# Front and attention joined in one block, with the second query tile moved among the first score tiles

## The chip, the cores and the metric

One Trainium2 chip, all 8 cores, one launch. Every core computes 256 of the 2048 tokens from start to end and reads all weights itself. The metric is the device time of the slowest core in microseconds. TensorE (PE) multiplies, VectorE (DVE), ScalarE (ACT) and GpSimd (POOL) do the elementwise work, and SyncE (SP) issues every DMA.

## The reference, cut to what matters

```
x = x + L0_xattn(layernorm(x), ctx)     # fp8-quantised block product, no attention in it
x = x + L0_ffn(layernorm(x))            # top-2 of 8 low-rank experts on a shared W1, W2; gelu
x = x + L1_xattn(layernorm(x), ctx)     # 16 heads of 32; q, k, v rounded to 127 steps, softmax rounded to 255 steps
x = x + L1_ffn(layernorm(x))            # ternary weights, squared relu

q = x @ Wq + bq;  k, v = ctx @ Wkv + bkv     # queries: own 256 tokens; keys, values: all 2048 context rows
scale_q = max|q * hd**-0.5| / 127 per head and row;  the same for k per head and row, for v per column
attn = softmax(q_rounded @ k_rounded^T);  rounded to steps of max/255;  out = attn @ v_rounded
```

## The kernel before

The program is three `nc.Block`s: `build_front`, `build_attention`, `build_output_and_bitlinear`. Each block ends with all engines waiting for each other. Inside a block each engine runs its own list of instructions in order, and semaphores tie the lists together.

**Front, opening.** SP loads the core's first context tile, then the value weights `WV` as four DMAs of 256 KB (L347), then three more context tiles, the inputs and the rest. PE starts with `v_plain(0)` (L938), which waits for each of the four weight blocks in turn; the transpose of the weight maxima `aw` (L1031) stands behind it in PE's list. DVE's cross product, layernorm and routing chain hangs on that transpose.

**Front, loop.** An iteration f (0 to 15) handles one block of 128 hidden units of the first feed-forward layer and one tile of 128 keys. PE's list of an iteration is: adapter product of expert choice 0 (`adapter(f, 0)`, L1007 to L1009), the hidden product of the next iteration (`w1(f + 1)`), from f = 0 to 3 a value tile, the key product of the next tile (`k_product(f + 1)`, L901 to L903 into `f_kp`), `adapter(f, 1)`, the down product of the iteration before (`down(f - 1)`: the expert product L1015 into `PT2` and six products into `ACC`), and last `k_transpose(f)` (L981), which turns the rounded key steps and waits for DVE's `k_steps(f)`. DVE's list is `k_steps(f)` (L707 to L725: bias, maximum of each head, scale, rounding, copy to bf16), from f = 0 to 3 a bias sum, the mix of the two experts (L844, L845) which waits for both gelus of ACT, the low half of its split (`f_mix_split`, L317), and in some iterations maxima (L682) or roundings (L702) of the values. ACT's list is gelu 0, the copy of the keys turned one iteration earlier (`k_copied(f - 1)`, L541), high halves of splits, gelu 1 (L619), value steps (L537), the high half of the mix (L489). The bank `KTR` is shared by the key transposes and four other results; `TURNS` fixes their order, and each waits for the copy or reduction of the one before. At f = 7, 8 and 9 these are sums of the weights, the value maxima and the value scales (L1095).

**Front, end.** After iteration 15, PE turns the key scales (L1119), does `down(15)`, then waits for DVE's masked sum `t2r` (L870 to L874) to add the adapter product `B2` (L1125). DVE adds the result to x, takes statistics, POOL the power, DVE normalises; PE turns the normalised rows (L1025) and makes the query products (L1132). DVE rounds the query tiles 0 and 1 (`head_steps`, L707 to L716, L889), PE turns them (L981 into `f_kp`), and ACT (heads 0 and 1 of each group, L642) and DVE (heads 2 and 3, L894) copy each into `query_stepsT`, which POOL had cleared (L482). SP writes the key scales to scratch (L385) and reads them back spread over all partitions, heads 0 to 4 (L395). Then comes the end of the block.

**Attention.** Eight tiles w = group of four heads x query tile (w % 2). A tile has eight units u = head x half of the keys. PE makes the scores of a unit (L1336), DVE multiplies them by the key scales and takes the maximum (`maxima`, L1283), POOL turns two maxima into a bias (L1233, L1234) and after it rounds a quarter of a 1 MB weight block to ternary (L1224, L1225), ACT takes the exponential of a head (L1254), PE turns the steps (L1356), ACT or DVE copy them (L1247, L1307), PE multiplies by the values (L1366). In PE's list the first ten score units (all of tile 0 and two of tile 1) stand ahead of the first transposes:

```
for u in range(U):
    scores(0, u)
for u in range(2):
    scores(1, u)
for w in range(NW):
    for j in range(HG):
        transposes(w, 2 * j)
```

In ACT's list a copy of tile 0's unit 0 (`copy_out`, L1247) stands between the exponentials of heads 1 and 2. SP's list in attention is: weight block 0, `Wp`, weight block 1 (L1193, L1199); then for each group of four heads the weight block 2g + 2, which waits until POOL has rounded the block two before (`wi_s`), and behind it the key scales of heads 5, 6, 7, 8 (L1205), each of which waits until its slot in a ring of five is free (`mx_s`).

## Time and the profile before

| | us |
|---|---|
| median of 3 runs | 391.33 (389.01 to 396.7) |
| the profiled execution | 390.59 |
| its span, first to last instruction of its slowest core (core 5) | 388.8 |
| spans of the eight cores | 377.3 to 388.8 |
| busy on core 5: PE, DVE, ACT, POOL | 318.4, 301.2, 216.5, 196.7 |
| mean granted clock of TensorE, core 5 | 0.939 |

All rows are of core 5. Times count from the start of its span; 1.8 us lie outside the span (390.59 - 388.8). A row of the timeline is: start, duration, engine, line, operation, output <- inputs, shapes, count, and in brackets how long the engine had been idle and what ended it. A granted clock of 1.00 is 2.4 GHz, 0.50 is 1.2 GHz.

### The profile page before, as it was taken

The numbers are of one execution on the slowest core, as the hardware profiler recorded it, in microseconds if no ns is written. First come the engines' busy times: TensorE is split into PE (matmuls) and PEld (weight loads), VectorE is DVE, ScalarE is ACT, GpSimd is POOL, SyncE is SP. The second block draws the span as 40 slices with busy tenths as digits, with TensorE's granted clock in tenths as the row PEclk, the third lists the DMA queues.
The fourth block names the chain that finished last, engine by engine and source line by source line (L and its number), as shares of the span: only waits on it lengthen the run. The fifth ranks groups of instructions, "written<-read, shape, count | busy, mean of one in ns | idle before, by whom it ended". The sixth has DMA issues, their size and how long they took to land. (4 is left out here: it accounts for less than half of the span.)

```text
span 388.8 us, 6234 instructions; the slowest of 8 cores (377.3 to 388.8 us)
## 1 busy us (share of the span) xinstructions
PE 318.4 (82%) x2223; PEld 215.4 (55%) x2223; DVE 301.2 (77%) x547; ACT 216.5 (56%) x351; POOL 196.7 (51%) x262
## 2 busy tenths in 40 slices
PE   1998798998899699799799656698688788877775
PEld 0343576876676577577687322146365566663332
DVE  0695848599955999879998546888799999957873
ACT  1274643674347554337456211369789899981561
POOL 1106595689748835347654110078756576725310
PEclk9999999999989699999899878569899999999989
DMA  6988700335537522245120092968989699200001
GB/s 122 351 283 263 226 3 0 110 109 177 175 91 259 179 68 69 67 109 136 67 69 0 13 268 80 306 212 243 291 245 275 250 286 358 64 3 1 1 0 56
DMA packets 17328, 57.21 MB, mean 147 GB/s; under 512 B 2320, under 2 KB 3088, under 8 KB 14224
## 3 DMA queue, kind: packets, MB, share of 16 engines
q1 hardware_dynamic: 17296, 56.80, 47.6%
q8 instruction: 18, 0.29, 0.3%
q14 instruction: 14, 0.11, 0.1%
HBM read 56.14 MB, written 0.66 MB: 146 GB/s over the span
## 5 line engine op out<-in xcount | busy, mean ns | idle before, releaser
L1283 DVE CUSTOM_DVE_ANT_0 d_scores<-d_ps,key_scales_bcast 128x1024 f32<-128x1024 f32 x64 | 75.9, 1218 | 7.6 <-DMA key_scales_bcast<-s_skT 5.1
L317 POOL TENSOR_TENSOR f_ffn_low<-f_ffn,f_w_high 128x512 fp32r<-128x512 f32 x32 | 46.8, 1464 | 59.4 <-ACT f_w_high L489 59.3
L1254 ACT ACTIVATE d_steps<-d_scores,d_bias,query_scales 128x2048 uint16<-128x2048 f32 x32 | 67.2, 2099 | 9.3 <-POOL d_bias L1234 9.3
L1336 PE MATMUL d_ps<-key_stepsT,query_stepsT 128*128 128x512 bf16 x128 | 43.3, 427 | 12.6 <-DVE d_max L1283 9.9
L1356 PE MATMUL d_pp<-identb,d_steps 128*128 128x128 bf16 x512 | 36.7, 224 | 7.3 <-DVE d_stepsT L1307 5.3
L1356 PEld LDWEIGHTS d_pp<-identb,d_steps 128*128 128x128 bf16 x512 | 30.4, 100 | 9.7 <-DVE d_stepsT L1307 6.7
L938 PE MATMUL f_kp<-wv,ctxT 128*128 128x512 f32 x56 | 27.4, 645 | 8.3 <-DMA wv<-in_Wkv 8.3
L489 ACT CAST f_w_high<-f_ffn 128x512 fp32r<-128x512 f32 x32 | 19.8, 619 | 21.8 <-DMA f_ffn<-in_ffn 21.2
L1233 POOL TENSOR_SCALAR d_minus_largest<-d_max,d_minus_sq 128x1 f32<-128x1 f32 x32 | 11.9, 372 | 38.6 <-DVE d_max L1283 37.8
L901 PE MATMUL f_kp<-f_wk_low_high,f_ctx_split 128*128 128x512 f32 x64 | 27.0, 422 | 3.4 <-DVE f_qk L707 3.0
L1366 PEld LDWEIGHTS d_po<-value_steps,d_stepsT 128*128 128x128 f16 x512 | 20.7, 96 | 15.0 <-DVE d_stepsT L1307 3.8
L902 PE MATMUL f_kp<-f_wk_low_high,f_ctx_split 128*128 128x512 f32 x64 | 26.0, 406 | 0.0
L903 PE MATMUL f_kp<-f_wk_low_high,f_ctx_split 128*128 128x512 f32 x64 | 25.8, 404 | 0.0
L1247 ACT COPY d_stepsT<-d_pp 128x512 uint32<-128x512 uint32 x37 | 20.9, 583 | 6.7 <-PE d_pp L1356 6.5
L938 PEld LDWEIGHTS f_kp<-wv,ctxT 128*128 128x128 f32 x56 | 11.3, 207 | 21.3 <-issue 12.5
L317 POOL TENSOR_TENSOR f_ctx_split<-ctxT,f_ctx_split 128x512 fp32r<-128x512 f32 x16 | 22.9, 1434 | 0.0
L1366 PE MATMUL d_po<-value_steps,d_stepsT 128*128 128x32 bf16 x512 | 22.2, 177 | 0.2 <-DVE d_stepsT L1307 0.2
L1336 PEld LDWEIGHTS d_ps<-key_stepsT,query_stepsT 128*128 128x128 bf16 x128 | 8.3, 101 | 25.0 <-DVE d_max L1283 22.0
L1225 POOL TENSOR_SCALAR ctxT<-d_w_rounded 128x512 bf16<-128x512 int16 x32 | 19.6, 612 | 2.8
L404 POOL TENSOR_TENSOR f_rstd<-f_ve,power 128x1 f32<-128x1 f32 x6 | 3.6, 594 | 33.6 <-DVE f_ve L654 33.6
L619 ACT ACTIVATE f_gelu<-f_ph,f_bias 128x256 f32<-128x256 f32 x16 | 7.6, 472 | 22.8 <-PE f_ph L1009 22.8
L901 PE MATMUL f_ph<-f_zT_split,f_w_high 128*128 128x256 f32 x64 | 19.2, 299 | 1.0 <-POOL f_ffn_low L317 0.9
(280 smaller groups left out, 854.5 us busy)
## 6 DMA issues: line engine op xcount, KB each, us to landing
key_scales_bcast<-s_skT SPq DMA_DIRECT2D x16, 1024.0 KB, 11.1
f_ffn<-in_ffn SPq DMA_DIRECT2D x16, 640.0 KB, 5.3
values_and_weights<-in_w1T SPq DMA_DIRECT2D x8, 512.0 KB, 6.3
values_and_weights<-in_w2T SPq DMA_DIRECT2D x8, 512.0 KB, 6.7
d_w<-in_w1T SPq DMA_DIRECT2D x4, 1024.0 KB, 10.8
d_w<-in_w2T SPq DMA_DIRECT2D x4, 1024.0 KB, 9.1
ctxT<-in_ctxT SPq DMA_DIRECT2D x3, 1024.0 KB, 13.6
ctxT<-in_ctxT SPq DMA_DIRECT2D x4, 256.0 KB, 8.6
```

The source lines that it names most:

```text
L317: return eng.tensor_tensor(out.bitcast(F32R), x, y, ALU.subtract)
L489: return act.copy(to.bitcast(F32R), of)
L901: pe.matmul(out, r(left[0]), r(right[0]), start=start, stop=False)
L902: pe.matmul(out, r(left[1]), r(right[0]), start=False, stop=False)
L903: return pe.matmul(out, r(left[0]), r(right[1]), start=False, stop=stop)
L938: last = pe.matmul(kp(("v", t)), CTX[:, t, k, :], WV[:, k, :], start=(k == 0), stop=(k == KB - 1))
L1247: act.copy(PT[:, u, :].bitcast(U32), PP[:, u % SLOTS, :].bitcast(U32)).then_inc(eva_s, 1)
L1254: act.activation(PI[:, j, :], S[:, j, :], ACT.Exp, bias=nb[:, w, j:j + 1], scale=c["sq"][:, w % QT, HG * (w // QT) + j:HG * (w // QT) + j ...
L1283: dve.tensor_tensor_reduce(S[:, j, h * HALF:(h + 1) * HALF], PS[:, u % 2, :], SK[:, head % RING, h * HALF:(h + 1) * HALF], 1.0, -3.0e38, A ...
L1336: last = pe.matmul(PS[:, h, q * 512:(q + 1) * 512], Q[:, w % QT, w // QT, j, :], K[:, w // QT, at:at + 512], start=True, stop=True)
L1356: last = pe.transpose(PP[:, u % SLOTS, t * 64:(t + 1) * 64].bitcast(BF16), PI[:, j, at:at + P].bitcast(BF16), c["identb"][:, :])
L1366: last = pe.matmul(PO[:, w % 2, j, :], PT[:, u, t * P:(t + 1) * P].bitcast(F16), V[:, v_slot(8 * h + t), HD * at:HD * (at + 1)], start=(h ...
```

## The change

- Front and attention share one block; there is no meeting of all engines between them. Each engine's attention list follows its front list, with waits where buffers are reused: PE waits for the last key copy, the two copies of query tile 0, and, before tile 1, the copy of query tile 1; SP waits for `down(15)` before weight block 0.
- Query tile 0 is rounded, turned and copied as before. DVE rounds query tile 1 after the maxima of unit 3 of attention tile 0. PE turns it behind the scores of unit 5. ACT copies all its four heads, between the exponential of head 1 and the copy of unit 0.
- PE turns the key steps of tile f - 1 at the end of iteration f instead of those of tile f. ACT copies tile f - 2 in iteration f.
- In the last iteration DVE does the mix first and `k_steps(15)` after it. PE does `down(15)`, then the key scales (now into bank 0 of `KP`), then the last key transpose.
- SP's order: weight block 0, key scales 0 and 1, `Wp`, key scales 2 and (after the query products) 3, weight block 1, key scales 4.
- The four loads of `WV` become two of 512 KB.
- PSUM is laid out in another order, and the query steps are turned into `PH` instead of `KP`. Some SBUF tiles move.

```diff
-for k in range(KB):
-    sp.dma_start(WV[:, k, :], a["Wkv"][k * P:(k + 1) * P, D:2 * D]).then_inc(wv_in[k], 16)
+for k in range(0, KB, 2):
+    of = a["Wkv"][k * P:(k + 2) * P, D:2 * D].rearrange("(k p) n -> p k n", p=P)
+    sp.dma_start(WV[:, k:k + 2, :], of).then_inc(wv_in[k // 2], 16)
...
-    TURNS.append(("k", f))
-TURNS.append(("s", 0))
+    if f >= 1:
+        TURNS.append(("k", f - 1))
+TURNS.append(("k", TT - 1))
# ACT, loop and end
-    if f >= 1:
-        k_copied(f - 1)
+    if f >= 2:
+        k_copied(f - 2)
...
-k_copied(TT - 1)
+k_copied(TT - 2)
 act.wait_ge(*of_pe("key_scales_transposed"))
-act.copy(SKT[:, :, :], blocks(KTR[:, 0:2 * P], P)).then_inc(of_act_s, 1)
+act.copy(SKT[:, :, :], blocks(KP[:, 0, 0:2 * P], P)).then_inc(of_act_s, 1)
+k_copied(TT - 1)
...
+queries_copied(0, range(2))
# DVE, loop and end
-    k_steps(f)
+    if f + 1 < FB:
+        k_steps(f)
...
+k_steps(TT - 1)
...
-for t in range(QT):
+def query_steps(t):
     dve.wait_ge(pq_s, t + 1)
...
+query_steps(0)
+dve.wait_ge(qz_s, 1)
+dve.wait_ge(qtr_s, 1)
# PE, end of an iteration, and end of the front
     if f >= 1:
+        down_t2(f - 1)
         down(f - 1)
-    k_transpose(f)
+        k_transpose(f - 1)
+down_t2(FB - 1)
+down(FB - 1)
 pe.wait_ge(sk_s, 1)
-turn(("s", 0))
...
-down(FB - 1)
+k_transpose(TT - 1)
 pe.wait_ge(t2r_s, 1)
...
+def query_transpose(t):
     pe.wait_ge(qi_s, t + 1)
-    steps_transpose(KP[:, t, :], KI[:, t, :]).then_inc(qtr_s, 1)
+    steps_transpose(PH[:, t, :], KI[:, t, :]).then_inc(qtr_s, 1)
+query_transpose(0)
# attention, SP
+sp.wait_ge(*front["loop_done"])
 load_w(0)
+sp.wait_ge(front["key_scales_out"], 32)
+load_scales(0)
+load_scales(1)
 sp.dma_start(c["wp"][:, :, :], a["Wp"].rearrange("(k p) n -> p k n", p=P)).then_inc(wp_in, 16)
+load_scales(2)
+load_scales(3)
 load_w(1)
+load_scales(4)
# attention, ACT
     exp(w, j)
+    if w == 0 and j == 1:
+        queries_copied(1, range(HG))
     before = w - 1 if j == 0 else w
# attention, DVE
-scale_tile(0, lambda u: None)
+def second_queries(u):
+    if u == 3:
+        query_steps(1)
+        negative_scales(1)
+
+negative_scales(0)
+scale_tile(0, second_queries)
# attention, PE
+pe.wait_ge(*front["keys"])
+pe.wait_ge(qca_s, 1)
+pe.wait_ge(qcd_s, 1)
 for u in range(U):
     scores(0, u)
+    if u == 5:
+        query_transpose(1)
+pe.wait_ge(qca_s, 2)
 for u in range(2):
     scores(1, u)
+pe.wait_ge(*front["values"])
# build_program: one block around both
+with nc.Block() as block:
+    @block.sync
+    def _(sp):
+        d[0](sp, f[0](sp))
...
```

## Rows read from the trace of the kernel before

**Rows 1.** Busy time by stretch: busy (count) of each engine, granted clock, DMA share, GB/s.

```profile
core 5: us, PE busy (x) PEld busy (x) DVE busy (x) ACT busy (x) POOL busy (x), PEclk, DMA share, GB/s
...
230.00:239.70 9.70, 9.70 (x20) 4.06 (x19) 2.96 (x7) 0.59 (x1) 0.00 (x0) 0.73 0.43 178
...
246.28:256.16 9.88, 7.97 (x17) 0.94 (x16) 9.51 (x17) 2.64 (x3) 2.90 (x7) 0.50 0.97 247
...
268.34:283.84 15.50, 11.26 (x149) 7.69 (x148) 11.49 (x23) 12.53 (x15) 10.41 (x22) 0.89 1.01 298
283.84:295.30 11.46, 10.00 (x156) 7.18 (x155) 11.46 (x23) 10.42 (x12) 7.78 (x17) 1.00 0.89 231
```

**Rows 2.** Timeline of the opening, SP and PE.

```profile
1.23 1.83 SPq L347 DMA_DIRECT2D wv<-in_Wkv  x4
...
8.32 6.16 PE L938 MATMUL f_kp<-wv,ctxT 128*128 128x512 f32 x8 [8.32 <-DMA wv<-in_Wkv]
```

**Rows 3.** Timeline of the loop, PE and DVE.

```profile
130.59 1.49 DVE L844 TENSOR_TENSOR f_mix<-f_gelu,f_ratio_bcast 128x256 f32<-128x256 f32 x1
130.72 0.61 PE L981 MATMUL f_ktr<-identb,f_qk_steps 128*128 128x128 bf16 x4 [3.50 <-DVE f_qk_steps L725]
...
162.56 1.10 PE L1095 MATMUL f_ktr<-query_stepsT,ones 128*128 128x512 f32 x2 [1.73 <-ACT key_stepsT L541]
...
186.69 0.40 PE L981 MATMUL f_ktr<-identb,f_qk_steps 128*128 128x128 bf16 x4 [2.34 <-DVE f_qk_steps L725]
```

**Rows 4.** Timeline of iteration 15 and the end of the front, all engines.

```profile
214.31 1.05 ACT L537 CAST value_steps<-value_steps 128x1024 bf16<-128x1024 int16 x1
...
213.73 1.56 DVE L710 TENSOR_SCALAR f_key_scales<-f_am 128x16 f32<-128x16 f32 x1
...
213.44 1.80 POOL L482 MEMSET query_stepsT<- 128x2048 f32 x1
...
216.79 0.40 PE L981 MATMUL f_ktr<-identb,f_qk_steps 128*128 128x128 bf16 x4 [2.04 <-DVE f_qk_steps L725]
...
221.00 0.42 DVE L870 SCALAR_TENSOR_TENSOR f_t<-f_pt,f_maskT 128x256 f32<-128x256 f32 x1 [2.58 <-PE f_pt L1015]
...
222.73 1.99 PE L1125 MATMUL f_acc<-f_b_adapter,f_t 128*128 128x512 f32 x4
```

**Rows 5.** Timeline from the query products to the first score unit, DVE and ACT.

```profile
239.79 0.69 DVE L707 TENSOR_TENSOR f_qk<-f_acc,f_bq 128x512 f32<-128x512 f32 x1 [0.19 <-PE f_acc L1132]
...
242.99 1.74 DVE L894 COPY query_stepsT<-f_kp 32x512 bf16<-32x512 bf16 x4
...
246.28 1.23 DVE L1283 CUSTOM_DVE_ANT_0 d_scores<-d_ps,key_scales_bcast 128x1024 f32<-128x1024 f32 x1 [0.98 <-PE d_ps L1336]
...
240.14 1.16 ACT L642 COPY query_stepsT<-f_kp 32x512 bf16<-32x512 bf16 x2 [9.04 <-PE f_kp L981]
```

**Rows 6.** Timeline of attention tiles 0 to 2, all engines.

```profile
253.50 0.69 POOL L1224 TENSOR_SCALAR d_w_rounded<-d_w,weight_inverse 128x512 int16<-128x512 f32 x1 [3.95 <-DMA d_w<-in_w1T]
...
255.71 2.09 ACT L1254 ACTIVATE d_steps<-d_scores,d_bias,query_scales 128x2048 uint16<-128x2048 f32 x1 [3.93 <-POOL d_bias L1234]
...
256.96 1.91 PE L1356 MATMUL d_pp<-identb,d_steps 128*128 128x128 bf16 x16
...
259.61 1.22 DVE L1283 CUSTOM_DVE_ANT_0 d_scores<-d_ps,key_scales_bcast 128x1024 f32<-128x1024 f32 x1 [1.07 <-issue]
...
261.71 0.33 SPq L1193 DMA_DIRECT2D d_w<-in_w1T  x1
262.08 6.02 SPq L1205 DMA_DIRECT2D key_scales_bcast<-s_skT  x4
...
272.55 1.23 DVE L1283 CUSTOM_DVE_ANT_0 d_scores<-d_ps,key_scales_bcast 128x1024 f32<-128x1024 f32 x1 [1.84 <-DMA key_scales_bcast<-s_skT]
...
276.78 1.22 DVE L1283 CUSTOM_DVE_ANT_0 d_scores<-d_ps,key_scales_bcast 128x1024 f32<-128x1024 f32 x1 [1.05 <-DMA key_scales_bcast<-s_skT]
...
280.28 1.22 DVE L1283 CUSTOM_DVE_ANT_0 d_scores<-d_ps,key_scales_bcast 128x1024 f32<-128x1024 f32 x1 [1.12 <-DMA key_scales_bcast<-s_skT]
```

More of the change, by code:

```diff
@@ L241, in build_front @@
         x_in = [S("x_in_%d" % j) for j in range(QT)]
-        wv_in = [S("wv_in_%d" % k) for k in range(KB)]
+        wv_in = [S("wv_in_%d" % n) for n in range(KB // 2)]
         wabs_in = [S("ffn_w_abs_in_%d" % n) for n in range(RA)]
@@ L254, in build_front @@
             "weight_high", "weight_low", "ctx_high", "ctx_low", "largest", "largest_reduced"))
-        wkh_s, wkl_s, ch_s, cl_s, pk_s, kf_s, kr_s, ki_s, ktr_s, kt_s = (S("k_" + k) for k in (
-            "weight_high", "weight_low", "ctx_high", "ctx_low", "product", "added", "rounded", "steps", "transposed", "copied"))
+        wkh_s, wkl_s, ch_s, cl_s, pk_s, kf_s, ki_s, ktr_s, kt_s = (S("k_" + k) for k in (
+            "weight_high", "weight_low", "ctx_high", "ctx_low", "product", "added", "steps", "transposed", "copied"))
         sk_s, sk_out = (S("key_scales_" + k) for k in ("ready", "out"))
@@ L1142, in build_attention @@
+        return {"engines": (sync, gpsimd, scalar, vector, tensor), "queries": (qca_s, qcd_s), "key_scales_out": sk_out,
+                "values": (vi_s, len(CHUNKS_OF_V)), "keys": (kt_s, TT), "loop_done": (down_s, FB),
+                "experts": (ffn_s, QT)}
+def build_attention(nc, c, a, s, front):
     U = 2 * HG
@@ L1171, in build_attention @@
         pt_s = m.sem("d_products")
+        qca_s, qcd_s = front["queries"]
         tr_s, eva_s, evd_s, o_s, v_s = (m.sem("d_" + k) for k in (
@@ new lines, in gpsimd, with ternary @@
+        def gpsimd(pool):
+            q = Steps(pool, q_s)
+            def ternary(n, i):
+                pool.wait_ge(wm_in[n % 2], 16 * (n // 2 + 1))
+                here = slice(i * (F // 4), (i + 1) * (F // 4))
+                scale = c["iw"][:, 0:1] if n < NB else c["si"][:, 4 * (n - NB) + i:4 * (n - NB) + i + 1]
+                to = c["w1i"][:, n, here] if n < NB else c["w2i"][:, 4 * (n - NB) + i, :]
+                q.then(pool.tensor_scalar(WI[:, :], WM[:, n % 2, here], scale, 0.0, ALU.mult, ALU.add))
+                pool.tensor_scalar(to, WI[:, :], 1.0, -1.0, ALU.min, ALU.max).then_inc(wi_s, 1)
+                pool.wait_ge(wi_s, n * HG + i + 1)
+            for w in range(NW):
+                if w < QT:
+                    pool.wait_ge(nsq_s, w + 1)
+                for j in range(HG):
+                    head = HG * (w // QT) + j
+                    pool.wait_ge(mx_s, w * U + 2 * j + 2)
+                    q.then(pool.tensor_scalar(ms[:, w, j:j + 1], mx[:, w, j, 0:1], mx[:, w, j, 1:2], nsq[:, w % QT, head:head + 1], ALU.max, ALU.mult))
+                    pool.tensor_scalar(nb[:, w, j:j + 1], ms[:, w, j:j + 1], LN255, None, ALU.add).then_inc(nb_s, 1)
+                    ternary(w, j)
+                if w == 0:
+                    pool.wait_ge(wp_in, 16)
+                    for k in range(KB):
+                        q.did(pool.tensor_scalar(c["wp"][:, k, :], c["wp"][:, k, :], c["sv"][:, k:k + 1], STEP, ALU.mult, ALU.mult))
@@ new lines, in scalar, with copy_out, exp @@
+        def scalar(act, queries_copied):
+            def copy_out(w, u):
+                act.wait_ge(tr_s, w * U + u + 1)
+                if w >= 1:
+                    act.wait_ge(pt_s, (w - 1) * U + u + 1)
+                act.copy(PT[:, u, :].bitcast(U32), PP[:, u % SLOTS, :].bitcast(U32)).then_inc(eva_s, 1)
+            def exp(w, j):
+                act.wait_ge(nb_s, w * HG + j + 1)
+                if w >= 1:
+                    act.wait_ge(tr_s, w * U - U + 2 * j + 2)
+                act.activation(PI[:, j, :], S[:, j, :], ACT.Exp, bias=nb[:, w, j:j + 1],
+                               scale=c["sq"][:, w % QT, HG * (w // QT) + j:HG * (w // QT) + j + 1],
+                               accum_out=rs[:, w % 2, j:j + 1]).then_inc(exp_s, 1)
+            for w in range(NW):
+                for j in range(HG):
+                    exp(w, j)
+                    if w == 0 and j == 1:
+                        queries_copied(1, range(HG))
+                    before = w - 1 if j == 0 else w
+                    for u in on_act(before):
+                        if (u // 2 + 1) % HG == j and before >= 0:
+                            copy_out(before, u)
+            for u in on_act(NW - 1):
+                if u // 2 == HG - 1:
+                    copy_out(NW - 1, u)
+            act.preload_act_table(ACT.Square)
```

1828 lines of the change are left out of this document (893 added, 935 removed).

## The prediction

> **What bounds the kernel now.** The page's chain of waits follows only the last block, because all engines meet at the end of each block, so I read the stretches around the change one by one: busy time by stretch first, then the timeline there, then who waited for whom.
>
> From 283.84 us on, attention is bound by DVE: a tile takes 11.46 us and DVE is busy for all of it [rows 1]. Tile 2 took 15.50 us with DVE busy for 11.49, so 4.0 us were lost there. The three rows that lose them are 1.84, 1.05 and 1.12 us of waiting for the key scales of heads 5, 6 and 7 [rows 6]. Their loads stand in SP's list behind weight block 2, issued at 261.71, which waited for POOL to round block 0; and POOL began that only at 253.50, after 3.95 us of waiting for the block, because SP issued it only after the meeting of the engines at 245 us. In the loop DVE is the bound in most iterations: at 130.59 it starts the mix with no wait, in the same iteration in which PE waited 3.50 us for it [rows 3]. Between the query products and the first score unit the work is serial.
>
> **The change part by part.** Times are in the clock of the profiled execution (span 388.8, measured time 390.59, both on core 5); the sum is made against 390.59. The median of the runs is 0.7 us above it.
>
> *Value weights in two loads.* PE's first product waits for the first block and starts at 8.32; the product takes 6.16 us, longer than all four blocks need to arrive, and the transpose of the weight maxima stands behind it [rows 2]. Doubling the first load delays its landing. SP spends 1.83 us on the four issues, 0.46 each, so the second 256 KB was issued 0.46 us after the first [rows 2] and the pair lands about that much later than the first alone. Everything behind the product is a chain, so I take +0.5 us. Bounds: 0 (if the pair's halves travel together with no loss) to +0.9, twice that spacing. SP also issues two instructions fewer, so later loads go out 0.9 us sooner, but PE does not wait for those before the product ends. The Trainium skill ("DMA: Bandwidth & Descriptors", section Bandwidth) advises batching transfers to 1 MiB or more, since each pays a fixed cost; by that rule this edit would be a small gain. The row speaks against it here: what waits needs the first quarter, not the whole.
>
> *Key steps turned an iteration later.* PE's waits in front of the key transpose in the loop are seven (3.50 the longest, 2.34 in iteration 11, 2.04 in iteration 15 [rows 3, 4]). In iterations 7 and 8 (0.40 and 1.08 us) the wait is for a reduction of DVE out of the shared bank, which the moved transpose needs just as well, so those stay. In iteration 9 the value scales wait 1.73 us for ACT's key copy [rows 3]; ACT's list has its copy at the same place, now of the tile before, so this stays too, and with it DVE's wait for gelu behind it. The waits of iterations 5, 6, 10 and 11 go: 3.50 + 0.61 + 0.30 + 2.34 = 6.75 us of PE. I price them at 0, because DVE had no idle time there: PE arrives earlier at the next first-choice gelu, and that stands in ACT's list behind the mix that DVE delivers. What is late next is DVE itself. Bounds: 6.75 us of gain if PE were the bound there, 1 us of loss if the shifted POOL work meets more DVE instructions. The new wait is that DVE's copy of tile t into its buffer needs the transpose of tile t - 2, now at the end of iteration t - 1. The tightest place had over 3 us of slack, so it costs nothing.
>
> *Last mix ahead of the last keys.* Before: DVE does `k_steps(15)`, PE turns them at 216.79, turns the scales, then does `down(15)`, and DVE's masked sum starts at 221.00 and ends 1.7 us later, where the adapter product starts at 222.73 [rows 4]. After: the mix is ready early, but ACT, which takes its high half, is busy with value steps until 214.31 + 1.05 = 215.36 [rows 4]. Then 0.4 us high half, handover, 0.4 us low half on DVE: 216.3. `k_steps(15)` follows in 3.0 us (tile 1 of the queries takes 242.99 - 239.79 = 3.2 with one instruction more [rows 5]): 219.3. Meanwhile PE finishes `down(15)`, so the masked sum starts at once and ends at 221.0 instead of 222.7: -1.7 us. The old run lost 1.4 us when L710 took 1.56 us beside POOL's clearing of the query tile [rows 4]; in the new order that instruction comes after it. Bounds -1.1 (POOL's clearing blocks the mix, which then ends after 215.36) to -2.1. The key scales leave only about 0.4 us sooner; they are needed 20 us later.
>
> *Second query tile among the first score units.* This is the largest edit, and I expect almost nothing of it. Before, from the end of tile 0's rounding at 239.6: DVE rounds tile 1 until 242.95 and makes four copies (1.74 us), then the engines meet, PE makes a score unit, and the first maximum starts at 246.28 [rows 5]; eight units take 9.88 us [rows 1], to 256.16. After: transpose 0.5, ACT's two copies 1.16 from 240.14 (DVE's two beside them) [rows 5] to 241.3, and a score unit 1.2: first maximum at 242.5, 3.8 us sooner. But the 3.2 us of rounding now stand between units 3 and 4, with 0.2 for the second negative scale. DVE's list is serial: 242.5 + 9.9 + 3.4 = 255.8, 0.3 us sooner than 256.16. And nothing of value happens before that. PE's transposes of tile 0 stand behind the scores of tile 1's second unit, which needs unit 7's maximum (256.96 before [rows 6]). ACT's copy of unit 0 waits for those transposes, and the exponential of head 2 stands behind it. The early exponentials of heads 0 and 1 (the second had to wait until 255.71 before [rows 6]) therefore move into time in which ACT is idle anyway. ACT's four copies of tile 1 take 2.3 us from about 251 and are hidden by the same idle time. On DVE the rounding now runs beside POOL's ternary work (0.69 us an instruction [rows 6]), as L710 did beside the clearing. The Trainium skill ("SBUF — State Buffer", section Who interferes with whom) has this as an exclusive lock: the later of the two blocks until the other ends. By it, up to two POOL instructions would be added to DVE's list; the trace agrees for L710 [rows 4]. From the rows the price of a collision is 0 to 1.4 us (1.56 against 0.18). I take +0.4, so the part comes to about 0 (-0.3 to +1.1).
>
> *SP's order.* Weight block 0 is loaded during the query stage. POOL no longer waits the 3.95 us. It rounds the fourth quarter of block 0 one POOL turn (2.3 us: two instructions of bias, two of rounding and handovers) after the last maximum of tile 0, 256.2 + 2.3 = 258.5, and not at 261.7. So weight block 2 and behind it the scales of heads 5, 6, 7 start 3.2 us sooner [rows 6], and land 3.2 us sooner, as the DMA share is 1.01 over that stretch [rows 1] and they come one after another. DVE needs head 5 at 272.55 - 1.84 = 270.7 (landing now 269.4: no wait), head 6 at 276.78 - 2.89 = 273.9 (landing 273.6: no wait), head 7 at 280.28 - 4.01 = 276.3 (landing 277.1: 0.8 wait). Gain 4.0 - 0.8 = -3.2. Bounds: 0, if the eight cores' loads crowd, to -4.0. What follows, tiles 3 to 7, is DVE's own pace and only shifts. Small waits of 1.1 us in tile 4 hang on slots that DVE frees and stay.
>
> Sum: +0.5 + 0 - 1.7 + 0 - 3.2 = -4.4. 390.6 - 4.4 = 386.2 us.
>
> **Rivals.**
> *A. The scales' loads do not come sooner, or land no sooner* (crowding; 5 MB instead of 3 MB now cross while the queries are made). For it: DMA is at its limit in both stretches. Against it: the queue stood idle between about 259 and 261.7, and this idle time is what is filled. Time 386.2 + 3.2 = 389.4.
> *B. The second query tile does what it was put there for*, hidden beside waits of DVE. It would give its 3.2 us on top: 383.0. Against it: DVE is busy for 9.51 of the 9.88 us [rows 1]; only a ramp that ended on PE or ACT could hide it.
> *C. The loop was bound by PE after all.* Up to 6.75 us more: 379.5; half of it 382.8. Against it: the mix at 130.59 had no wait [rows 3].
> *D. The other side: TensorE stays at 1.2 GHz in attention tile 1.* The ramp ran at a granted clock of 0.50 [rows 1], the first transposes too (1.91 us for 16, [rows 6]), and at 259.61 DVE had already waited 1.07 us for scores behind them. The new ramp has a hole: PE idles some 3 us while DVE rounds tile 1. A tile has 10.00 us of PE work in 11.46 at full clock [rows 1]; at half clock it is bound by PE and loses about 0.75 us per us. To eat 4.4 us the low clock must last 5.9 us longer than before; for a whole tile it costs 8.5: 386.2 + 8.5 = 394.7. For it: idle PE was followed by the low clock in the query products too (0.73 over 9.70 us [rows 1]). Against it: once the transposes came, PE was busy without a break and the clock was back within 3 us. The Trainium skill ("TensorE: Matmul & The Clock Gate", Part 1) has the clock follow how busy the array has been, which speaks for this rival's direction.
>
> **How the numbers follow.** Forecast 0.52; A 0.17; B 0.08; C 0.10; D 0.13. A measurement of this kernel tells about 2% from no change, so faster means under 383.5 and slower over 399.2. Faster: half of B, most of C, and the forecast's own good tail (query products at full clock), 0.18. Slower: the tail of D only, 0.03. Same: 0.79. The range 382.2 to 391.0 reaches from the upper half of C to the lower third of D; it leaves out about 2 in 10.
>
> **What the new profile would show.** Right: the first maximum of attention 3 to 4 us closer to the end of query tile 0's rounding, but the last of tile 0 almost where it was relative to it; no wait of POOL for weight block 0; waits of DVE for key scales falling from 5.1 to about 2 us; no waits of 3.50 and 2.34 us before the key transpose, but those of iterations 7 to 9 still there, and the loop as long as before within 1 us. Wrong: a loop shorter by several us (C); tile 1 longer than 12.5 us with a granted clock near 0.5 (D); tile 2 still 15 us long (A); the first product ending before 14.5 us.

## The result, and the profile after

| | us |
|---|---|
| changed kernel, median of 10 runs | 387.40 (385.35 to 388.51) |
| kernel before, median of its 10 runs beside it | 392.92 (389.01 to 401.1) |
| ratio of the two | 0.9894, 95% interval 0.9868 to 0.992 |
| profiled execution, slowest core 1 | 387.89, span 386.2 |

The change makes the kernel 1.1% faster, 4.1 us of 390.6, which is less than the 2% that count as a change, and close to the forecast (386.2). In some executions one die shows a lower granted clock and the time is some per cent longer; the ratios in this document leave these out, the medians do not. The sum hides errors of both signs, so the lengths of the stages are needed. Each is the time between two instructions, named in the table by the program's names; the numbers are means over the eight cores, of one profile each, with the lowest and highest core.

```
stage                                          before                  after
start to first value product             7.36 ( 6.05  9.06)      9.38 ( 7.95 10.44)
start to transpose of the maxima        13.61 (12.38 14.80)     15.20 (13.21 16.65)
transpose to first mix                  61.78                   61.70
first mix to mix of iteration 14       131.38 (129.5 133.5)    130.60 (127.9 132.3)
mix of it. 14 to adapter product        12.82 (12.18 13.30)     11.24 (11.14 11.54)
adapter product to query rounding       13.25 (12.24 13.78)     13.54 (13.02 14.48)
query rounding to first maximum          9.83 ( 9.78  9.87)      5.73 ( 5.72  5.73)
query rounding to output of tile 0      36.89 (35.03 39.02)     34.84 (34.41 34.97)
query rounding to output of tile 1      48.84 (46.23 51.34)     46.38 (45.88 46.95)
```

The output of tile 0 stands inside tile 2 on DVE. From the output of tile 1 to the end of the span both kernels take the same, 102.8 and 102.6 us. Nearly everything of the gain is in the last rows and in "mix of it. 14"; the opening lost 1.6 us.

All rows of after below are of core 1. The opening, in the timeline (start, duration, engine, line, ..., idle time and what ended it), answers to [rows 2]:

```profile
1.23 0.93 SPq L343 DMA_DIRECT2D wv<-in_Wkv  x2
2.20 5.27 SPq L338 DMA_DIRECT2D ctxT<-in_ctxT  x3
...
10.17 6.15 PE L942 MATMUL f_kp<-wv,ctxT 128*128 128x512 f32 x8 [10.17 <-DMA wv<-in_Wkv]
...
14.14 0.69 DVE L731 TENSOR_REDUCE f_aw<-ctxT 128x4 f32<-128x512 f32 x1 [0.59 <-DMA ctxT<-in_ctxT]
...
16.16 0.27 PE L1037 MATMUL f_pt<-ident,f_aw 128*16 128x128 f32 x1
```

The product starts at 10.17; before, it was 8.32 on core 5 and 9.06 on core 1. The transpose of the maxima waits for two things: its place behind the product in PE's list, and DVE's maximum of the fourth context tile, which here ends at 14.83, 1.3 us ahead.

PE in the loop, timeline; against [rows 3]:

```profile
151.28 0.38 PE L985 MATMUL f_ktr<-identb,qk_steps 128*128 128x128 bf16 x4 [2.39 <-DVE f_wtotal L839]
...
165.41 1.10 PE L1101 MATMUL f_ktr<-query_stepsT,ones 128*128 128x512 f32 x2 [1.78 <-ACT key_stepsT L536]
...
171.72 0.40 PE L985 MATMUL f_ktr<-identb,qk_steps 128*128 128x128 bf16 x4
```

The waits for the key steps are gone; the one for the value scales is 1.78 instead of 1.73, as forecast. A wait of 1.89 us for ACT's key copy, ahead of the sums of the weights in iteration 7, is new.

End of the front; against [rows 4]:

```profile
213.56 0.89 DVE L844 TENSOR_TENSOR f_mix<-f_gelu,f_ratio_bcast 128x256 f32<-128x256 f32 x1 [0.52 <-ACT f_gelu L614]
...
216.22 0.43 DVE L314 TENSOR_TENSOR f_mix_split<-f_mix,f_mix_split 128x256 fp32r<-128x256 f32 x1 [1.32 <-ACT f_mix_split L484]
...
219.56 0.42 DVE L871 SCALAR_TENSOR_TENSOR f_t<-f_pt,f_maskT 128x256 f32<-128x256 f32 x1
...
221.28 1.98 PE L1133 MATMUL f_acc<-f_b_adapter,f_t 128*128 128x512 f32 x4 [1.18 <-DVE f_t L875]
```

The masked sum (L871) starts with no wait where it waited 2.58 us for PE.

Ramp of attention; against [rows 5, 6]:

```profile
240.57 1.23 DVE L1305 CUSTOM_DVE_ANT_0 d_scores<-d_ps,key_scales_bcast 128x1024 f32<-128x1024 f32 x1 [0.92 <-PE d_ps L1365]
...
245.16 0.69 DVE L706 TENSOR_TENSOR qk<-f_acc,bq 128x512 f32<-128x512 f32 x1
...
246.60 0.32 DVE L709 TENSOR_SCALAR query_scales<-am 128x16 f32<-128x16 f32 x1
...
247.24 0.37 DVE L714 TENSOR_SCALAR rq<-rq 128x16 f32<-128x16 f32 x1
...
256.24 0.33 SPq L1208 DMA_DIRECT2D d_w<-in_w1T  x1
...
257.65 1.23 DVE L1305 CUSTOM_DVE_ANT_0 d_scores<-d_ps,key_scales_bcast 128x1024 f32<-128x1024 f32 x1 [1.26 <-issue]
...
274.67 1.22 DVE L1305 CUSTOM_DVE_ANT_0 d_scores<-d_ps,key_scales_bcast 128x1024 f32<-128x1024 f32 x1 [0.33 <-DMA key_scales_bcast<-s_skT]
```

and the busy time by stretch of its eight units (busy and count of PE, PEld, DVE, ACT and POOL, granted clock, DMA share, GB/s), which answers to the second row of [rows 1]:

```profile
240.57:253.90 13.33, 7.25 (x20) 1.23 (x18) 12.63 (x24) 6.68 (x8) 5.71 (x12) 0.62 0.69 238
```

Tile 0 takes 13.33 us instead of 9.88, because the 3.4 us of rounding now stand in it. Counted from the first rounding of the queries (234.85), its last maximum ends at 19.05 us. Before, the first rounding was 9.83 us ahead of the first maximum, so the last maximum ended at 9.83 + 9.88 = 19.7. The third unit of tile 1 (257.65) starts 22.8 us after it on core 1; in the mean over the cores it starts after 22.7 us, before after 23.0. The long waits for key scales are gone: DVE's waits for them fell from 5.1 to 2.5 us on core 5, and from 3.0 to 1.1 in the mean over the cores. Weight block 2 is issued 21.4 us after the first rounding, on every core; on core 5 before it was 261.71 - 236.42 = 25.3. On core 5 the scales of heads 5, 6 and 7 landed 36.1, 40.3 and 43.8 us after the first rounding before, and 33.2, 36.5 and 39.9 us after it now.

### The profile page after: what moved, and what is told of

It is laid out like the page before. It is cut to its first block and busy times, and to the rows that moved or that the text cites. A ratio compares the mean times of both kernels' runs of the same rounds, so it can differ in the third digit from the quotient of the medians.

```text
span 386.2 us, 6226 instructions; the slowest of 8 cores (377.3 to 386.2 us)
## 1 busy us (share of the span) xinstructions
PE 316.5 (82%) x2223; PEld 213.5 (55%) x2223; DVE 300.0 (78%) x546; ACT 216.8 (56%) x353; POOL 197.6 (51%) x262
## 5 line engine op out<-in xcount | busy, mean ns | idle before, releaser
L314 POOL TENSOR_TENSOR f_ffn_low<-f_ffn,f_w_high 128x512 fp32r<-128x512 f32 x32 | 47.8, 1499 | 57.4 <-ACT f_w_high L484 57.1
L1365 PE MATMUL d_ps<-key_stepsT,query_stepsT 128*128 128x512 bf16 x128 | 41.3, 410 | 12.1 <-DVE d_max L1305 9.7
L484 ACT CAST f_mix_split<-f_mix 128x256 fp32r<-128x256 f32 x16 | 6.5, 404 | 33.3 <-DVE f_mix L845 33.3
L905 PE MATMUL f_acc<-f_w_high,f_mix_split 128*128 128x512 f32 x32 | 19.9, 622 | 0.0
```

The lines of the kernel that those rows point to most:

```text
L314: return eng.tensor_tensor(out.bitcast(F32R), x, y, ALU.subtract)
L484: return act.copy(to.bitcast(F32R), of)
L905: pe.matmul(out, r(left[0]), r(right[0]), start=start, stop=False)
L1365: last = pe.matmul(PS[:, h, q * 512:(q + 1) * 512], Q[:, w % QT, w // QT, j, :], K[:, w // QT, at:at + 512], start=True, stop=True)
```

## The experiments

The runs stand in three groups, each on one chip with the kernel before beside it. Stage lengths are means over eight cores of one profile, as above; those called before come from the one profile of the kernel before.

### The opening

The value weights in four loads again, in the changed kernel:

```diff
-for k in range(0, KB, 2):
-    sp.dma_start(WV[:, k:k + 2, :], of).then_inc(wv_in[k // 2], 16)
+for k in range(KB):
+    sp.dma_start(WV[:, k, :], a["Wkv"][k * P:(k + 1) * P, D:2 * D]).then_inc(wv_in[k], 16)
```

> The changed kernel with the value weights in four loads of 256 KB again. Means over the eight cores: in the changed kernel the first value product starts at 9.38 us, in the kernel before at 7.36. Theory W (what waits needs the first quarter; the doubled first load delays it): the start returns to 7.4 (6.9 to 7.9), the stretch from there to the first mix stays at 67.5 to 68.0, and the time falls by 1.5 to 2.0 us to about 385.6. Rival (the later start is chance of the opening, or comes from the other order of the buffers): the start stays at 9.0 to 9.8, time 387.4. Second rival (something later in the opening is late anyway and takes the gain): start at 7.4, but the stretch to the first mix grows by 2 us, time 387.4.

Time 386.76 us, ratio to the kernel before 0.9858 (0.9769 to 0.9946), an interval too wide to tell half a per cent. The product starts at 7.80 us in the mean, the transpose at 14.32; one core met a late context tile (transpose at 18.07), and the stretch to the first mix grew by 1.0. So the second rival has something: the product's start is not passed on whole.

The kernel before with two loads (the reverse edit, alone):

> The kernel before with its value weights in two loads of 512 KB, nothing else changed. Means over the cores in the kernel before: first product at 7.36 us, the transpose of the maxima of the first context tiles at 13.61, first mix at 75.39. Theory W2 (two waits end there together, PE's product and DVE's maxima of the fourth context tile, which the two loads do not delay): the product starts 1.5 to 2 us later at 8.9 to 9.4, the transpose only 0.6 to 1.2 later at 14.2 to 14.8, the first mix at 76.0 to 76.7, time +0.8 on the kernel before. Rival W (all of the product's delay is passed on): transpose at 15.2 to 15.6, first mix at 77.0 to 77.4, time +1.6 to +2.0. Third (it is chance of the opening, no delay): 75.4.

Ratio 1.0006 (0.997 to 1.0041), an interval that holds both no loss and 1.0 us. The product starts at 9.24, the transpose at 15.16, nearer to W than to W2. The first mix can't be compared: this chip's clock dipped (last section). One profile differs from another of the same kernel by almost as much as the theories differ (the changed kernel a second time: transpose at 14.43 instead of 15.20). Over all profiles whose SP issues both weights and context:

```
                             first product   DVE's 4th maximum ends   transpose
four loads, 3 profiles            7.59              13.55               13.82
two loads,  9 profiles            9.07              13.87               14.81
```

(Four: the kernel before, the first run here, and the last version below. Two: all others but the two with ACT as issuer.) The product starts 1.5 us later, and 1.0 us of it arrives at the transpose; the rest is hidden behind DVE's maximum of the fourth context tile. With four loads PE stands idle ahead of the transpose, waiting for that maximum, on 15 of the 24 cores of these profiles; with two loads on 5 of 72. Core 1 of the last version below (four loads) shows it in the timeline: the product is over, and the transpose waits for DVE.

```profile
8.77 5.49 PE L939 MATMUL f_kp<-wv,ctxT 128*128 128x512 f32 x8 [8.77 <-DMA wv<-in_Wkv]
...
12.69 2.02 DVE L731 TENSOR_REDUCE f_aw<-ctxT 128x4 f32<-128x512 f32 x3 [4.61 <-DMA ctxT<-in_ctxT]
...
14.85 0.27 PE L1034 MATMUL f_pt<-ident,f_aw 128*16 128x128 f32 x1 [0.59 <-DVE f_aw L731]
```

Does it help to issue the loads from two engines? First the first context tile from ACT, with four loads:

```diff
-load_own(0)                       # SP
+act.dma_start(CTX[:, 0, :, :]..., a["ctxT"][0, :, 0:D]).then_inc(first_in[0], 16)
```

> As the first run of this group, but the first context tile, which SP issued ahead of the value weights, is issued by ACT, so that SP's first instruction is the first block of the weights. Theory (the start of the first product hangs on when the issues leave, 0.46 to 0.93 us each): the product starts another 0.4 to 0.8 us sooner than with four loads behind the context tile, at about 6.8, time about 385.0. Rival (the first bytes are slow whoever issues them: the eight cores share the memory, some 100 GB/s for each in the first microseconds): no difference, 7.4 and 385.6. Second rival (ACT's issue puts off the load of its function table and its first copy): start sooner, but the first mix not.

386.11 us, ratio 0.9813 (0.9716 to 0.991). Product at 7.91, now behind the context tile, transpose at 14.54, first mix at 76.46 (76.33 with SP alone): which is the rival, no difference.

Then all four context tiles from ACT, with the ramp of the next section:

> The changed kernel with the value weights in four loads, the new ramp, and the first four context tiles issued by ACT while SP issues the weights. Means over the cores: the transpose of the maxima stands at 15.2 us in the changed kernel and at 13.6 to 14.3 with four loads, where DVE's maximum of the fourth context tile ends 0.14 us ahead of it. Theory I (SP's eight issues of 0.46 to 0.93 us each hold the fourth tile up): the maximum ends 1 us or more sooner, transpose at 12.5 to 13.3. Rival T (2 MB have to cross, and the rate sets it): 13.5 to 14.5, no gain, and the first product later than 7.8 because weights and context now share the first microseconds.

382.29 us (one run). Product at 6.96, but DVE's fourth maximum ends at 14.04 and the transpose stands at 14.36: rival T. The issues were not what held the opening up; sharing the first microseconds between weights and context helps the one at the cost of the other.

### The loop

Key steps turned in their own iteration again, with the turns of the bank to match:

```diff
-if f >= 2: k_copied(f - 2)        # ACT
+if f >= 1: k_copied(f - 1)
-k_transpose(f - 1)                # PE, end of iteration f
+if f < TT - 1: k_transpose(f)
```

> The changed kernel with the key steps of tile f turned in iteration f again. Mean over the cores of the stretch from the first mix to the mix of iteration 14: 130.60 us in the changed kernel (129.5 to 130.2 in three variants that left the loop alone), 131.38 before. Theory L (DVE bounds the loop; PE's waits for the key steps are hidden): 129.5 to 131.4, the waits of 3.5 and 2.3 us are back in PE's list, time the same within 1 us, 387.4. Rival C (PE bounds part of the loop): the stretch grows by 2 us or more, to 132.5 and beyond, time 389.5 or more.

Its profiled execution took 388.8 us. First mix to mix of iteration 14: 130.29, where the other three kernels on that chip have 129.3 to 130.2 and the kernel before had 131.38. Theory L; rival C falls. PE's waits for the key steps are back, and DVE starts the mix beside the longest of them without a wait (core 1, timeline):

```profile
141.34 0.42 DVE L843 TENSOR_TENSOR f_mix<-f_gelu,f_ratio_bcast 128x256 f32<-128x256 f32 x1
...
141.47 0.60 PE L984 MATMUL f_ktr<-identb,qk_steps 128*128 128x128 bf16 x4 [4.11 <-DVE qk_steps L723]
```

A small thing was not expected: the next stretch is 11.81 instead of 11.24, on all eight cores. PE turns key tile 14 ahead of the adapter products of iteration 15, so the gelus come later, and the last mix starts 4.09 us after that of iteration 14 instead of 3.42 (core 1 of both).

### The end of the front

DVE's order undone, PE's kept:

```diff
-if f + 1 < FB:
-    k_steps(f)
+k_steps(f)                        # every f, ahead of its mix
...
-k_steps(TT - 1)
```

> The changed kernel with the last key steps ahead of the last mix on DVE again; PE's order as changed. Mean over the cores from the mix of iteration 14 to the adapter product: 11.24 us in the changed kernel, 12.82 before. Theory M (the mix has the down product behind it, the key steps have nothing that is needed soon): 12.6 to 13.2, time about 389.0. Rival (PE's order alone brings the gain: the down product no longer stands behind the key scales' transpose): 11.2 to 11.6, time 387.4.

387.59 us, ratio 0.9837 (0.9798 to 0.9876). The stretch is 11.08 us, shorter than in the changed kernel: my theory M fell. The fourth corner, DVE's order as changed and PE's as before:

```diff
-down_t2(FB - 1)
-down(FB - 1)
+k_transpose(TT - 1)
 pe.wait_ge(sk_s, 1)
 ...                               # key scales turned
-k_transpose(TT - 1)
+down_t2(FB - 1)
+down(FB - 1)
```

> The fourth corner of the end of the front: DVE's last mix ahead of the last key steps, as changed, but PE's order as before the change (last key transpose, key scales, and only then the down product). The other three, from the mix of iteration 14 to the adapter product: both old 12.82 us, both new 11.24, only PE's order new 11.08. Theory P (what stood in the way was PE's down product behind the key scales; DVE's order does nothing by itself): 12.8 to 14.0, as PE now also waits for the later key steps. Rival M (as in the prediction: the mix ahead of the keys carries the gain): 11.2 to 12.0.

388.36 us (one run), and the stretch is 14.24, even above P's range.

```
mix of it. 14 to adapter product     PE: keys, then down     PE: down, then keys
DVE: last keys, then mix                   12.82                   11.08
DVE: mix, then last keys                   14.24                   11.24
```

PE's order is the whole gain; DVE's by itself costs. One thing besides the two orders differs in the table: in its first cell, the kernel before, the key steps are turned in their own iteration. In the cell to its right the later turn does not help: the last mix starts 7.2 us after that of iteration 14 in both, with DVE busy all the way. In the changed kernel, at the lower right, it does: 0.6 us, as the run above showed. In the upper cell of the right column (core 1, timeline) PE made the expert product L1017 before DVE even had the mix, and the masked sum L869 follows the mix without a wait:

```profile
216.21 1.80 POOL L478 MEMSET query_stepsT<- 128x2048 f32 x1
...
216.49 1.56 DVE L709 TENSOR_SCALAR f_key_scales<-am 128x16 f32<-128x16 f32 x1
...
218.89 1.08 PE L1017 MATMUL f_pt<-f_gelu,f_ffn 128*128 128x512 f32 x2
...
219.41 0.42 DVE L843 TENSOR_TENSOR f_mix<-f_gelu,f_ratio_bcast 128x256 f32<-128x256 f32 x1
...
220.76 0.42 DVE L314 TENSOR_TENSOR f_mix_split<-f_mix,f_mix_split 128x256 fp32r<-128x256 f32 x1 [0.47 <-ACT f_mix_split L484]
...
221.10 0.42 DVE L869 SCALAR_TENSOR_TENSOR f_t<-f_pt,f_maskT 128x256 f32<-128x256 f32 x1
```

The 1.56 us instruction beside POOL's clearing is back too, and the stretch is short all the same. In the last cell of the left column PE waits for the late key steps with the expert product behind them:

```profile
213.31 0.40 PE L985 MATMUL f_ktr<-identb,qk_steps 128*128 128x128 bf16 x4 [2.71 <-DVE qk_steps L724]
...
213.77 1.60 PE L1019 MATMUL f_pt<-f_gelu,f_ffn 128*128 128x512 f32 x2
...
215.41 0.42 DVE L871 SCALAR_TENSOR_TENSOR f_t<-f_pt,f_maskT 128x256 f32<-128x256 f32 x1 [2.15 <-PE f_pt L1019]
```

### The ramp of attention

Both query tiles rounded and turned ahead of the scores, the rest as changed:

```diff
 query_steps(0)
+query_steps(1)                    # and gone from behind unit 3
 query_transpose(0)
+query_transpose(1)                # and gone from behind unit 5
```

> The changed kernel with query tile 1 rounded and turned ahead of the first score unit, as before the change; everything else, SP's order too, as changed. Mean over the cores of the stretch from the first rounding of the queries to the first output of attention (inside tile 2): 34.84 us in the changed kernel. Theory S (DVE's list is serial, the place of the 3.4 us in it does not matter): 34.5 to 35.4, the first maximum 3.3 us later, the output where it was, time 387.0 to 388.0. Rival B (the second tile is hidden in waits of the ramp where it stands now): 37.5 to 38.2, time 390.4.

388.57 us, ratio 0.9961 (0.9921 to 1.0). First rounding to output of tile 0: 35.20 instead of 34.84. The first maximum came 2.8 us later, 0.4 of that is left at the output of tile 0, and nothing at that of tile 1 (46.41 against 46.38). The stages say theory S. The times do not agree with it: they lie above its range, and the ratio is 0.7% above that of the changed kernel (0.9894), 2.6 us. The profiled execution, at 386.41 us, was the second fastest of ten, so the stages may not show what the others lost. Where that is stays open.

SP's order undone:

```diff
-load_w(0)
 sp.wait_ge(front["key_scales_out"], 32)
-...                               # scales 0 and 1, Wp, scales 2 and 3, block 1, scales 4
+for head in range(RING):
+    load_scales(head)
+sp.wait_ge(qca_s, 1)
+sp.wait_ge(qcd_s, 1)
+load_w(0)
+...                               # Wp, block 1
```

> The changed kernel with the order of SP's loads as before: the five key scales first, weight block 0 only once query tile 0 is copied, then the output weights and weight block 1. Theory Q (the gain in attention is SP's order): POOL waits 3 to 4 us for weight block 0 again, weight block 2 and the key scales behind it leave 2 to 3 us later, DVE waits for the scales of heads 5 to 7 again on the cores on which they are late, and the stretch from the first rounding of the queries to the first output grows on the slow cores from 34.8 to 37 to 39, time 389.5 to 390.6. Rival (the gain is the missing meeting of the engines, or the second query tile's place): the stretch stays at 34.8 to 35.3, time 387.4.

391.89 us, ratio 1.0022 (0.9984 to 1.0059): the whole gain is gone. The stretch is 39.48 (37.5 to 41.4), longer than in the changed kernel on all cores and than before the change on all but core 1. Core 1, timeline:

```profile
245.74 0.69 POOL L1244 TENSOR_SCALAR d_w_rounded<-d_w,weight_inverse 128x512 int16<-128x512 f32 x1 [5.25 <-DMA d_w<-in_w1T]
...
247.95 2.10 ACT L1274 ACTIVATE d_steps<-d_scores,d_bias,query_scales 128x2048 uint16<-128x2048 f32 x1 [5.23 <-POOL d_bias L1255]
...
250.16 2.34 ACT L638 COPY query_stepsT<-f_ph 32x512 bf16<-32x512 bf16 x4
...
252.55 1.89 PE L1364 MATMUL d_ps<-key_stepsT,query_stepsT 128*128 128x512 bf16 x4 [4.12 <-ACT query_stepsT L638]
...
253.72 1.23 DVE L1304 CUSTOM_DVE_ANT_0 d_scores<-d_ps,key_scales_bcast 128x1024 f32<-128x1024 f32 x1 [3.53 <-issue]
```

POOL waits 5.25 us for weight block 0, the bias of head 1 stands behind it, ACT's exponential of head 1 behind that, ACT's copy of query tile 1 behind that, and PE's scores of tile 1 behind the copy. Before the change the copy was made before attention began, and the same kind of wait (3.95 us of POOL [rows 6]) held up no scores of tile 1. The early load of block 0 is therefore what the second query tile's place needs.

Theory Q had the direction right, the size too small (its time was 389.5 to 390.6) and the path wrong. DVE waited for no key scales in this run, on any core, and the whole loss is there by the third unit of tile 1, which starts 27.3 us after the first rounding instead of 22.7. So this run shows what a late block 0 costs the ramp; it does not measure what SP's order gives through the scales. That is read from the two traces, before and after, alone.

A third place for query tile 1:

```diff
 query_steps(0)
-...                               # DVE's copies of heads 2 and 3
+query_steps(1)
# ACT
-last = act.copy(...)
-last.then_inc(qca_s, 1)
+act.copy(...).then_inc(qca_s, 1)  # each head released by itself
-queries_copied(0, range(2))
+queries_copied(0, range(HG))
+queries_copied(1, range(HG))      # ahead of exp(0, 0)
# PE
 for u in range(U):
+    if u % 2 == 0: pe.wait_ge(qca_s, u // 2 + 1)
     scores(0, u)
-    if u == 5:
+    if u == 1:
         query_transpose(1)
```

> A third place for query tile 1, with nothing else changed: DVE rounds tile 1 straight behind tile 0 and copies nothing; ACT copies all heads of tile 0, each released to PE by itself, and those of tile 1 behind them, ahead of the first exponential; PE turns tile 1 behind the second score unit. Theory S (only DVE's list counts, and DVE idles 2.5 us between the first rounding and the first maximum in the changed kernel): the second rounding fills that gap and DVE loses its two copies (0.86 us); the first maximum comes at 6.4 to 7.0 us after the first rounding (5.73 in the changed kernel, 8.50 with both tiles ahead of the scores), no rounding stands among the maxima, and the stretch from the first rounding to the first output falls from 34.84 to 32.5 to 33.2 us; time about 385.5. Rival (the end of the ramp is set by ACT's exponentials or by the key scales, which do not come sooner): the stretch stays at 34.5 to 35.2 and DVE shows 2 us more of waits there, time 387.4.

387.01 us where the kernel before took 393.28, ratio 0.983 (0.9771 to 0.9889). First maximum at 6.67 us, output of tile 0 at 31.83: 3.0 us less than in the changed kernel, more than expected. DVE's two copies of query tile 0 (0.86 us) went to ACT in the same run, and the 3.0 us are for all of it. DVE on core 1, timeline:

```profile
230.10 0.69 DVE L705 TENSOR_TENSOR qk<-f_acc,bq 128x512 f32<-128x512 f32 x1 [5.55 <-PE f_acc L1134]
...
233.53 0.69 DVE L705 TENSOR_TENSOR qk<-f_acc,bq 128x512 f32<-128x512 f32 x1 [0.26 <-PE f_acc L1134]
...
236.77 1.22 DVE L1299 CUSTOM_DVE_ANT_0 d_scores<-d_ps,key_scales_bcast 128x1024 f32<-128x1024 f32 x1
...
239.30 1.23 DVE L1299 CUSTOM_DVE_ANT_0 d_scores<-d_ps,key_scales_bcast 128x1024 f32<-128x1024 f32 x1 [0.16 <-PE d_ps L1355]
```

The second rounding runs while PE turns, ACT copies and PE scores tile 0, and the first maximum follows it without a wait. The idle time that hides it lies between the first rounding and the first maximum.

### All together

Four loads, this ramp, and one more edit at the end of the front: DVE's masked sum inside the last key steps, right behind their scales, and PE's adapter product ahead of the last key transpose.

```diff
+k_steps(TT - 1, masked_sum)       # called once the key scales are there
# PE, behind the key scales' transpose
+pe.wait_ge(t2r_s, 1)
+...                               # adapter product
 k_transpose(TT - 1)
```

> The changed kernel itself, as the measure for the next run of this group, on the same chip in the same rounds. Every theory expects its ratio to the kernel before at 0.987 to 0.992 again, and the same stage lengths as in its first profile except those of the opening, which depend on the clock that the chip grants between 25 and 65 us.

> The changed kernel with three edits together: value weights in four loads; both query tiles rounded back to back and all copied by ACT (the ramp of the run before); and at the end of the front DVE's masked sum inside the last key steps, as soon as the down product's first part is there, with PE's adapter product ahead of the last key transpose. Expected by stages against the changed kernel, means over the cores: first mix 0.6 to 0.8 us sooner; mix of iteration 14 to the adapter product from 11.24 to 9.7 to 10.0, of which 1.0 is left at the first rounding of the queries, because DVE must finish the key steps before it adds the result; first rounding to first output 31.8 instead of 34.8. Sum -4.5: some 382.9 where the changed kernel takes 387.4, ratio to the kernel before 0.977. Rival (later stages give it back: key scales late, or the output block waiting for loads): the stages show it, but tiles 2 to 7 grow, and the time is 385 to 386.

The changed kernel repeated its stages (first rounding to output of tile 0 in 34.74 us, end of the front 11.22). In the same rounds the kernel before took 391.59 us, the changed kernel 386.82 (ratio 0.9863, 0.9814 to 0.9912) and this version 383.37 (0.9784, 0.9733 to 0.9835), beside an expected 0.977. The two intervals touch, but of the five executions of each that enter its ratio, the slowest of this version (384.53) equals the fastest of the changed kernel (384.52). By stages against the changed kernel's profile of this group: transpose of the maxima 13.52 instead of 14.43, mix of iteration 14 to adapter product 10.02 instead of 11.22 (expected up to 10.0), from the same mix to the first rounding 22.69 instead of 24.24, rounding to output of tile 0 31.50 instead of 34.74. It is faster than both kernels. The profile is of its fastest execution (379.78 us).

## Why the prediction was right or wrong

*Value weights, +0.5 (bounds 0 to +0.9): mis-sized.* Nine profiles against three give +1.0 at the transpose, just outside the bound. Two things were wrong in the step. The pair's landing was taken as one issue spacing later than the first block (0.46 us), but it lands 1.5 us later (8.93 against 7.45, means of the same profiles). The bytes of the pair are only half of that: with four loads the second block, too, had landed at 8.15. With two, the second pair and the next context tile were issued up to 1.1 us sooner and were in flight beside the first pair; that they held it up is likely, but no run separates it. And I named one wait in front of the transpose; there are two, and the second, DVE's maximum of the fourth context tile, hid the rest. The rule weighed there, batching to 1 MiB (Trainium skill, "DMA: Bandwidth & Descriptors", section Bandwidth), would have made the edit a gain; the runs show a loss of 1.0 us.

*Key steps later, 0: right for the loop.* Undoing it left the loop where it was, within the spread of the profiles. The waits of iterations 5, 6, 10 and 11 are gone and those of 7 to 9 remain, that of iteration 7 longer than before (2.39 us instead of 0.40, with the new one of 1.89 ahead of it) and still without effect. A side gain of 0.6 us in the stretch behind the loop was not in the forecast.

*Last mix ahead of the last keys, -1.7: near in size (-1.6), in part by luck, and wrong in its reason.* Of the 1.6 us, 0.6 come from the later key steps: without them the stretch is 11.81, so that this edit by itself gives 12.82 - 11.81 = 1.0, just less than its lower bound of 1.1. The prediction gave the gain to DVE's order, with PE "meanwhile" finishing the down product. The four corners show that PE's order carries it. What ended DVE's wait before was the expert product [rows 4], and that stood behind the key transpose and the key scales in PE's list, not behind the mix. It needs no mix at all, only the gelus.

*Second query tile among the first units, 0 (-0.3 to +1.1): right by the stages.* -0.3 us at tile 1's third unit, and +0.4 at the output of tile 0 when it is undone; the 2.6 us by which that run's ratio is worse are not explained. The collision was small: two short instructions of the rounding took 0.32 and 0.37 us on core 1, beside POOL, where they take 0.17. What the step missed is what it would cost with weight block 0 late (the undone SP order, +4.6 us), so it was not free by itself, and that the idle time worth filling was 3 us earlier.

*SP's order, -3.2 (0 to -4.0): right in its path by the traces, somewhat small.* Weight block 2 goes out 3.9 us sooner against the first rounding, not 3.2. DVE's waits for scales fell by 2.6 us on core 5; by stages (first rounding to output of tile 1) core 5 gained 50.84 - 46.94 = 3.9 us for this and the step above together, against -3.2. The four cores that were late before (1, 2, 5, 7) gained 4.4 in the mean, the other four 0.6. The time is that of the slowest core, so this term counts almost whole; the mean over the cores says 2.5. Which cores are late differs from one profile to the next, so the split is that of one profile. Undoing the order did not test this path, as the time was lost at another place.

Sum by stages for the late cores: +1.0 - 1.6 - 4.4 = -5.0, and the ratio gives -4.1. The 0.9 between them is less than what the loop and the query products vary from one profile to the next (129.3 to 131.4 and 12.7 to 13.5 us with nothing changed there). I do not settle it further.

Rivals: A fell (on core 5 the scales land 2.9 to 3.9 us sooner), C fell, D fell (the granted clock in the ramp's eight units was 0.62, before 0.50; tile 1 took 12.37 us on core 1, where its sign was over 12.5, at a granted clock of 0.86). B was wrong for the place in the change and right as an idea: moved into the gap, with DVE's two copies taken over by ACT, the second query tile gave 3.0 us.

## What to carry to other kernels

When a wait ends on an engine, look up what stands ahead of the awaited instruction in that engine's list before giving the gain to the consumer's own order: here a product that needed neither keys nor mix stood behind both. Work moved off the critical path must land where its own engine idles; a place among busy instructions of the same engine gives nothing, whatever starts sooner. An undone edit can lose its time at another place than the one where the edit gained it, so look where it is lost before calling the gain explained. And for the first load of a program, count what its first reader needs, and what is in flight beside it.

## What was not expected of the hardware

*The granted clock of the opening was lower on one chip.* Busy time by stretch, core 1, from 25 to 65 us (columns as above). First the changed kernel on its own chip, then the run with DVE's old order, whose code is the same up to the last iteration of the loop:

```profile
25.00:35.00 10.00, 10.00 (x31) 4.50 (x30) 6.57 (x11) 5.99 (x13) 3.19 (x3) 1.00 1.00 254
35.00:45.00 10.00, 8.98 (x32) 5.07 (x31) 8.59 (x31) 4.78 (x10) 6.10 (x6) 1.00 0.95 284
...
55.00:65.00 10.00, 9.27 (x54) 7.71 (x54) 6.90 (x21) 3.52 (x9) 9.92 (x13) 1.00 0.00 1
```

```profile
25.00:35.00 10.00, 10.00 (x27) 4.48 (x26) 7.01 (x12) 6.42 (x13) 2.74 (x3) 0.81 0.91 222
35.00:45.00 10.00, 9.18 (x25) 3.79 (x25) 6.01 (x22) 2.60 (x7) 3.85 (x4) 0.90 0.99 287
...
55.00:65.00 10.00, 10.00 (x59) 8.40 (x58) 4.36 (x15) 3.34 (x8) 10.00 (x10) 0.89 0.00 1
```

PE was busy without a break from 25 to 35 us in both, and yet the clock fell to 0.81 on the second chip. In all four kernels of that group the stretch from the transpose to the first mix took 64.2 to 64.5 us, on the other chips 61.7 to 62.0. That is 2.6 us, more than most single edits here give, so times of different groups were not compared. The four were run together, so chip and moment are not told apart.

*A collision can stand unseen in a short stretch.* DVE's 0.18 us instruction took 1.56 us beside POOL's clearing both before and in the run with DVE's old order, on all eight cores, although the second of these is the shortest end of the front but one. The exclusive lock that the Trainium skill describes ("SBUF — State Buffer", section Who interferes with whom) agrees with the rows: DVE's instruction ends at 218.05, the clearing at 218.01. DVE is busy from there to the last mix, and the down product and the adapter product stand behind that mix, so by an estimate from these rows up to 1.4 us (1.56 - 0.18) of that run's 11.08 are the collision's. No run moves the clearing alone.
